# A graph network on one core: the first pass over all nodes is taken apart and set beside other phases

**Profile.** One profiled execution on the slowest core, in us unless ns is written; L12 is line 12 of the kernel. 1 busy time (PEld: TensorE's weight loads), 2 busy tenths in 40 slices (PEclk: granted clock), 3 DMA queues, 4 the chain that ended last, 5 costly groups with the idle time before them and its releaser, 6 DMA issues. The chain is left out here.

```text
span 5577.6 us, 54547 instructions
## 1 busy us (share of the span) xinstructions
PE 3261.7 (58%) x10889; PEld 1795.3 (32%) x10894; DVE 3961.9 (71%) x13617; ACT 2262.3 (41%) x4484; POOL 2175.2 (39%) x2150
## 2 busy tenths in 40 slices
PE   4764444444537748758231444332333499999998
PEld 1224444444413424424121442221333233333332
DVE  5998888888837877778656454444655388888888
ACT  1335555555537734424264221001433244444443
POOL 3555555555416614234131425663777400000000
PEclk9995555555558868879555665555555699999999
DMA  2002222222223424233396983786333222222221
GB/s 102 1 14 62 77 77 77 70 78 76 68 56 100 107 52 61 55 45 68 59 213 140 212 179 78 84 80 93 85 95 98 72 70 73 73 68 72 70 73 47
DMA packets 595361, 457.33 MB, mean 82 GB/s; under 512 B 221275, under 2 KB 532941, under 8 KB 594674
## 3 DMA queue, kind: packets, MB, share of 16 engines
q1 hardware_dynamic: 531156, 332.15, 20.5%
q0 software_dynamic: 63872, 121.71, 14.5%
HBM read 244.45 MB, written 215.40 MB: 82 GB/s over the span
## 5 line engine op out<-in xcount | busy, mean ns | idle before, releaser
L1902 PE MATMUL last_ps_z<-k_w,last_at 128*128 128x512 f32 (+1 forms) x1580 | 882.0, 640 | 0.0
L1957 DVE SCALAR_TENSOR_TENSOR last_res<-last_z,last_gate,last_res 128x128 f32<-128x128 f32 x2765 | 775.5, 346 | 47.3 <-issue 3.0
L1925 ACT ACTIVATE last_z<-last_ps_z 128x1024 f32<-128x1024 f32 (+1 forms) x395 | 404.1, 1023 | 664.9 <-PE last_ps_z L1903 664.9
L1877 POOL DMA_DIRECT2D out<-last_res x79 | 42.7, 540 | 1114.5 <-DVEq L1960 1114.5
L749 POOL DMA_INDIRECT gat_g<-gat_out,gat_rec x200 | 214.2, 1071 | 446.6 <-DMA gat_rec<-records_d 397.9
L749 POOL DMA_INDIRECT gat_g<-in_x,gat_rec x200 | 208.3, 1041 | 257.0 <-DMA gat_rec<-records_d 201.7
L1811 PE MATMUL first_ps_t<-k_ident,first_row 128*128 128x128 f32 (+1 forms) x395 | 104.4, 430 | 343.9 <-ACTq L1768 343.9
L1903 PE MATMUL last_ps_z<-k_b3s,k_onesb 3*128 3x512 bf16 (+1 forms) x790 | 304.6, 386 | 0.0
L1902 PEld LDWEIGHTS last_ps_z<-k_w,last_at 128*128 128x128 f32 (+1 forms) x1580 | 234.3, 188 | 161.5 <-issue 161.5
L1903 PEld LDWEIGHTS last_ps_z<-k_b3s,k_onesb 3*128 3x128 bf16 (+1 forms) x790 | 71.8, 91 | 600.7 <-issue 600.7
L1341 POOL DMA_INDIRECT hop_g<-hop,hop_rec x200 | 198.3, 991 | 127.0 <-DMA hop_rec<-records_j 73.1
(11 more groups left out here) (385 smaller groups left out, 9296.2 us busy)
## 6 DMA issues: line engine op xcount, KB each, us to landing
node_rows<-first_row SPq DMA_DIRECT2D x78, 660.0 KB, 3.5
last_row<-node_rows SPq DMA_DIRECT2D x78, 660.0 KB, 4.0
first_x<-in_x SPq DMA_DIRECT2D x78, 320.0 KB, 4.2
out<-last_res POOLq DMA_DIRECT2D x78, 320.0 KB, 2.4
gat_out<-gat_orow SPq DMA_DIRECT2D x75, 256.0 KB
hop<-hop_orow SPq DMA_DIRECT2D x50, 256.0 KB, 3.1
gat_rec<-records_d SPq DMA_DIRECT2D x75, 96.0 KB, 2.6
x_src<-gat_g SPq DMA_DIRECT2D x25, 256.0 KB, 2.6
```

The lines of the kernel that those rows point to most:

```text
L1902: nc.tensor.matmul(ps_z[b][0:q, hs, :], at_[w][:, t, 0:q], K.w3[:, hs, :], start=True, stop=False)
L1925: nc.scalar.activation(z[w][0:q, t], ps_z[b][0:q], ACT.Relu).then_inc(s.zread[b], 1)
L1957: nc.vector.scalar_tensor_tensor(out=res[w][0:q, t, :], in0=z[w][0:q, t, k, :], scalar=gate[w][0:q, t, k:k + 1], in1=before, op0=ALU.mult, ...
```

**Starting point.**

| | us |
|---|---|
| median of three runs | 5564.79 |
| profiled execution: its time, its span | 5579.56, 5577.6 |
| PE busy | 3261.7 |
| DVE busy | 3961.9 |
| ACT busy | 2262.3 |
| POOL busy | 2175.2 |

**Reference program.**

```python
h = relu(layernorm(x)); x = x + gatv2_three_layers(h, edges, edge_attr)
h = relu(layernorm(x)); x = x + gcn(h, edges, weight) + bias     # with self loops
h = relu(layernorm(x)); x = x + lightgcn(h, edges, edge_weight)  # (h + 3 hops) / 4
h = relu(layernorm(x))
x = x + sum_k softmax(h @ W_dict + b_dict)[k] * relu(gcn_k(h) + b[k])   # 8 heads
```

**Modification.** The pass over the nodes becomes a pipeline of 98 groups of 512 rows (`dense_sp`, `dense_pe`, `dense_act`, `dense_dve`), each of ten stages, which other phases call between their own steps, in the order that `planned` lays down. 49 groups run beside the new phase `records`, 49 beside messages, update and the three hops, which get four steps of lag for it. The first norm is taken on transposed nodes: TensorE subtracts the mean by a product with `centre` and sums the squares by a product with `mean`; the scale is applied after the product with `weight`. The additions of a bias leave Pool for DVE and ACT. The records are made in two halves of 6,400 edges: all gathers of counts first, then all scatters. The self terms aren't stored any more: messages keep their scale and shift on the chip and the update makes them again from x. `x_src` and `x_dst` lie in DRAM with 2 KB for each partition. The hops are pipelined over chunks, and the GCN bias in the update is added by TensorE. `spread_u` takes the last flags from `nstart`.

```diff
+GN = 4
+XS = 7
...
+LAGS = 4
...
+def packed(dram, start):
+
+    c = start // CH
+    return dram[c * P:(c + 1) * P, :].rearrange("p (t d) -> p t d", t=T)
...
+def records(nc, K, a):
...
+        @block.gpsimd
+        def _(gp):
+            gp.wait_ge(s.s_idx, 1)
+            for n in range(steps):
+                if n < NB:
+                    for t in range(n * T, (n + 1) * T):
+                        for m in range(2):
+                            nc.gpsimd.indirect_dma_start(inf[:, m, t, :], None, K.info[:, :],
+                                                         bass.IndirectOffsetOnAxis(ap=idx[:, m, t:t + 1], axis=0)
+                                                         ).then_inc((s.s_inf0, s.s_inf1)[t // HALF], 16)
+                else:
+                    for t in range((n - NB) * T, (n - NB + 1) * T):
+                        if t % HALF == 0:
+                            gp.wait_ge(s.s_made, t // HALF + 1)
+                        if t == 0:
+                            gp.wait_ge(s.s_ea, 32)
+                        nc.gpsimd.indirect_dma_start(K.recd[:, :], bass.IndirectOffsetOnAxis(ap=pos[:, 0, t:t + 1], axis=0),
+                                                     rec[:, t, :], None).then_inc(s.s_sent, 16)
+                        nc.gpsimd.indirect_dma_start(K.recj[:, :], bass.IndirectOffsetOnAxis(ap=pos[:, 1, t:t + 1], axis=0),
+                                                     recj[:, t, :], None).then_inc(s.s_sent, 16)
+            gp.wait_ge(s.s_sent, K.NT * 32)
...
+            for n in range(steps):
+                for half in (0, 1):
+                    if n == NB // 2 * (half + 1):
+                        act.wait_ge(s.s_arg, half + 1)
+                        nc.scalar.activation(root[:], arg[:], ACT.Sqrt).then_inc(s.s_root, 1)
+                for k in K.plan["rec"][n]:
+                    dense_act(nc, act, K, K.dense, k)
...
+            for n in range(steps):
+                for half in (0, 1):
+                    if n == NB // 2 * (half + 1):
+                        make(half)
+                for k in K.plan["rec"][n]:
+                    dense_dve(nc, v, K, K.dense, k)
 
...
+def chunk_steps(eng, K, lag, body, at=None, work=None):
...
-    for n in range(K.NCH + lag):
-        body(n, n % SLOTS, stages(n, n % SLOTS, True))
+    for n in range(K.NCH + (LAGS if work else lag)):
+        if n < K.NCH + lag:
+            body(n, n % SLOTS, stages(n, n % SLOTS, True))
+        if work:
+            for k in K.plan[at][n]:
+                work(k)
 
...
-                    sp.dma_start(rows_of(K.xs, at), g[w][:, 0:T, :]).then_inc(s.keep[w], 16)
-                    sp.dma_start(rows_of(K.xd, at), g[w][:, T:2 * T, :]).then_inc(s.keep[w], 16)
...
-                    sp.dma_start(rows_of(K.vs, at), h[w][:, T:2 * T, :]).then_inc(s.sv[w], 16)
-                    sp.dma_start(rows_of(K.vd, at), h[w][:, 2 * T:3 * T, :]).then_inc(s.sv[w], 16)
+                    sp.dma_start(packed(K.xs, at), x[w][:, 0:T, :]).then_inc(s.stx[w], 16)
+                    sp.dma_start(packed(K.xd, at), x[w][:, T:2 * T, :]).then_inc(s.stx[w], 16)
                     sp.wait_ge(s.s_row, c + 1)
                     sp.dma_start(rows_of(K.tabu, at), urow[w][:]).then_inc(s.st[w], 16)
...
-                    act.wait_ge(s.sv[w], 32 * turn(c, w))
-                    for k in range(3):
-                        for t in range(T):
-                            nc.scalar.activation(h[w][:, k * T + t, :], x[w][:, (0, 0, T)[k] + t, :], ACT.Relu,
-                                                 bias=sh[:, k * T + t:k * T + t + 1],
-                                                 scale=sc[:, k * T + t:k * T + t + 1])
+                    if c >= 2:
+                        act.wait_ge(s.s_tm, c - 1)
+                    for t in range(T):
+                        nc.scalar.activation(h[c % 2][:, t, :], x[w][:, t, :], ACT.Relu,
+                                             bias=sh[:, t:t + 1], scale=sc[:, t:t + 1])
                     nc.scalar.drain().then_inc(s.s_h, 1)
...
-                        last = nc.tensor.matmul(ps_y[:, T + t, :], ydt[:, t, :], K.w1[:], start=True, stop=True)
+                    for t in range(2 * T):
+                        y = yst if t < T else ydt
+                        nc.tensor.matmul(ps_y[:, t, :], y[:, t % T, :], K.w1[:], start=True, stop=False)
+                        last = nc.tensor.matmul(ps_y[:, t, :], K.onesb[0:3, 0:P], K.b1s[:], start=False, stop=True)
                     last.then_inc(s.s_mm, 1)
 
...
                     nc.scalar.activation(L.sd[:], L.var[:], ACT.Sqrt).then_inc(s.s_sd, 1)
+                if c1:
+                    c, w, at = c1
+                    act.wait_ge(s.ld[w], turn(c, w) * 32 + 32)
+                    if c >= 2:
+                        act.wait_ge(s.s_xp, c - 1)
+                    for k in range(2):
+                        for t in range(T):
+                            j = c * T + t
+                            nc.scalar.activation(vv[c % 2][:, k * T + t, :], x[w][:, k * T + t, :], ACT.Relu,
+                                                 bias=K.selfsh[:, k, j:j + 1], scale=K.selfsc[:, k, j:j + 1])
+                    nc.scalar.drain().then_inc(s.s_v, 1)
+                if c3:
+                    c, w, at = c3
...
-            chunk_steps(v, K, 3, body)
+
+            chunk_steps(v, K, 3, body, "upd", lambda k: dense_dve(nc, v, K, K.dense, k))
 
...
-                        g[u][:, t, :], None, source[:, :],
-                        bass.IndirectOffsetOnAxis(ap=rec[u][:].bitcast(I32)[:, t, word:word + 1], axis=0)
-                    ).then_inc(s.gat[u], 16)
-
-            ahead(gp, K, gathers)
+            def body(n, u, stage):
+                if c := stage(0):
+                    c, w, at = c
+                    gp.wait_ge(s.rec[w], turn(c, w) * 16 + 16)
+                    for t in range(T):
+                        nc.gpsimd.indirect_dma_start(
+                            g[w][:, t, :], None, source[:, :],
...
                     cols = es[:, 1:CH + 1] if n < 2 else ac[:]
                     for t in range(T):
                         last = nc.tensor.transpose(ps_o[:, t, :], cols[:, t * P:(t + 1) * P], K.ident[:])
                     last.then_inc(s.s_tr, 1)
+                if c := stage(1):
+                    c, w, at = c
+                    pe.wait_ge(s.s_m, c + 1)
+                    pe.wait_ge(s.s_sum, c)
+                    for t in range(T):
+                        last = nc.tensor.transpose(ps_m[:, t, :], m[:, t, :], K.ident[0:P, 0:P])
+                    last.then_inc(s.s_tm, 1)
+
...
+                    v.wait_ge(s.gat[w], turn(c, w) * (16 * T) + 16 * T)
+                    v.wait_ge(s.rec[w], turn(c, w) * 16 + 16)
+                    v.wait_ge(s.s_tm, c)
+                    nc.vector.tensor_tensor(m[:], g[w][:], rec[w][:, :, J_W:J_W + 1].to_broadcast((P, T, D)), ALU.mult)
+                    nc.vector.drain().then_inc(s.s_m, 1)
+
...
+def group(K, G, i):
+
+    if not 0 <= i < G.count:
+        return None
+    at = (G.first + i) * GN * D
+    return i, min(D, (K.N - at) // GN), at
+
+
+def group_rows(dram, q, at):
+
+    return dram[at:at + q * GN, :].rearrange("(p t) d -> p t d", t=GN)
+
+
+def dense_sp(sp, K, G, k):
+
+    s = G.s
+    if g := group(K, G, k - 10):
+        i, q, at = g
+        sp.wait_ge(s.row, i + 1)
+        sp.dma_start(group_rows(K.rows, q, at), G.row[i % RS][0:q]).then_inc(s.st[i % RS], 16)
+        if i == G.count - 1:
+            for u in range(min(RS, G.count)):
+                sp.wait_ge(s.st[u], 16 * len(range(u, G.count, RS)))
+    if g := group(K, G, k):
+        i, q, at = g
+        if i >= XS:
+            sp.wait_ge(s.x3, i - XS + 1)
+        sp.dma_start(G.x[i % XS][0:q], group_rows(K.x, q, at)).then_inc(s.ld[i % XS], 16)
+
...
+def dense_pe(nc, pe, K, G, k):
+
+    s = G.s
+    if g := group(K, G, k - 1):
+        i, q, at = g
+        pe.wait_ge(s.ld[i % XS], 16 * (i // XS + 1))
+        pe.wait_ge(s.x1, i)
+        if i >= 7:
+            pe.wait_ge(s.h3t, i - 6)
+        for t in range(GN):
+            last = nc.tensor.transpose(G.ps_a[:, t, 0:q], G.x[i % XS][0:q, t, :], K.ident[0:q, 0:q])
+        last.then_inc(s.t1, 1)
+    if g := group(K, G, k - 2):
+        i, q, at = g
+        pe.wait_ge(s.x1, i + 1)
+        pe.wait_ge(s.hs, i)
+        nc.tensor.matmul(G.ps_b[:, :, 0:q], K.centre[:], G.x1t[:, :, 0:q], start=True, stop=True).then_inc(s.c1, 1)
+    if g := group(K, G, k - 8):
+        i, q, at = g
+        pe.wait_ge(s.h3t, i + 1)
+        pe.wait_ge(s.row, i)
+        for t in range(GN):
+            last = nc.tensor.matmul(G.ps_v[0:q, t, 0:HEADS], G.h3t[:, t, 0:q], K.wd[:], start=True, stop=True)
+        last.then_inc(s.lg, 1)
+    if g := group(K, G, k - 3):
+        i, q, at = g
+        pe.wait_ge(s.hs, i + 1)
+        pe.wait_ge(s.sd0, i)
+        for t in range(GN):
```

(285 more changed lines are left out.)

439 lines of the change are left out of this document (129 added, 310 removed).

**Estimate beforehand.** The prediction took Pool's transfers to bound the records' window and DMA or Pool the phases after it: 5565 - 595 + 25 = 4995 us, less some 20 us for pipelining the hops, 4975 us, range 4820 to 5120.

**Effect.** The edit cost 8.8% of the run time.

| | us | ratio to before, 95% interval |
|---|---|---|
| before, median | 5564.19 | |
| after, median of four runs | 6053.28 (6052.8 to 6063.22) | 1.0882 [1.0863, 1.0901] |
| span of the profiled execution | 6050.8, before 5577.6 | |

A forecast was written before the change was run, and what follows sets the result against it.

The forecast's parts named there:

- The records' window: Records with half of the pass: Pool's 400 transfers take about 530 us, DVE's half fits below; window shrinks by about 595 us.
- Messages, update and hops: Other half of the pass put into these phases: they end near even, 1090 to about 1115 us.
- The slower end that was named: Whole kernel: the pass's waits add nearly their whole old step, 98 groups at 11.4 us; about 6055 us, chance 0.03 slower.
- The phases from the gates on: Tail of the kernel from the gates on: its time stays as before.
- The messages: Messages phase, bound by DMA at share 1.00: dropped self terms and longer x packets save about 25 us.
- The update: Update phase, bound by DMA at share 0.96: dropped self terms and longer x packets save about 25 us.
- the prediction's 12 us a step: Stand-alone pass before: DVE busy 931 of 1140 us over 79 steps of five tiles, some 12 us each.

**Why the prediction was wrong.**

**The main cause.** Every step of the new pass is one ring through three engines: DVE 7.1 us, then TensorE 5.6 us, then ScalarE 5.5 us, and DVE begins the next step only after that, 18.5 us a step in which each engine works for about a third to a half. The ring is closed by waits on buffers that have a single copy, chiefly DVE's wait to write the last norm's scale until ScalarE has used the scale of the group before, and TensorE's wait to write the logits' PSUM until DVE has read those of the group before. With the scale in two buffers alone the kernel took 5743 us in place of 6053; with DVE's reading of the logits moved to the start of its step alone, 5551 us; with both, 5337 us, 0.959 of the kernel before. In these kernels the engines do the same work on the pass, and nothing but buffers and order was changed, so the slowdown of 489 us comes from the order and the buffers of the steps. TensorE's clock isn't its cause: with the scale in two buffers it was granted 0.54 beside the records, as before that edit, and the step still fell from 18.0 to 15.2 us.

**The records' window: the step that failed.** It was taken as bound by Pool, 400 transfers at 1.25 us, about 530 us, since DVE's half of the pass, 49 groups at 7.5 us, would fit below. Both sizes were right: Pool was done some 600 us into the window even with a wait of 86 us in its middle, and DVE's work is 7.1 us a step. But work of 7.1 us a step isn't a step of 7.1 us. Groups followed at 18.0 us, so the pass ended the window, over 300 us after Pool: its last addition began at 1337 us, and at 1545 us before. The window gave 208 us in place of 595. With both waits cut Pool was done after 518 us, at 933 us, and the pass still ended after it, at 1007 us. The diff shows the waits that make the ring, and they were not followed from one step to the next.

**Messages, update and hops: the larger miss.** The forecast was 1090 to 1115 us, since the pass's 90 us of DVE work a phase would fit, or nearly fit, into the time in which DVE stood idle there. Measured from DVE's first instruction of the messages to its first of the gates, this stretch went from 1158 to 1825 us. With the whole pass moved beside the records it took 1141 us, so the phases themselves aren't to blame, and half of the pass costs 684 us there, 14.0 us a group of the ring's 18. That is the price of one instruction stream for each engine: a pass step stands between two chunks of a hop, and DVE, which carries the hop's chain, waited 11.36 us inside the pass step for ScalarE before it could return. With both waits cut, the price is (1442.5 - 1141.1) / 49 = 6.2 us a group, and in one step of the first hop DVE came back after 8.7 us in place of 18.9. So the idle time of DVE in these phases didn't take the pass for nothing even then: the stretch took 1442.5 us where it took 1158 before, and this is some 280 of the 362 us by which the kernel with both waits cut, 5337 us, misses the forecast of 4975. The ring explains the slowdown; that the gain without it was 227 us and not 590 is mostly due to this step.

**The slower end that was named.** The prediction gave 6055 us for the case that the pass's dependent waits, in order between those of the host phases, add nearly their whole old step; that mechanism is what came, but it got a chance of 3%. That its 6055 us lies 2 us from the measured 6053 is luck, for two errors cancel. Beside the records it added Pool's 500 us and 49 old steps of 11.4 us, 1059 us in all, where the window took 927 us: the step is longer, 18 us, but Pool works inside it. Beside the other phases it added 559 us for 49 groups, where they cost 684.

**The sizes that were right.** The phases from the gates on stayed (1678 and 1686 us). The messages did gain, 44 us without the pass; which of their edits did it, the dropped self terms with ScalarE's work for them or the longer packets, wasn't told apart. The update did not: DMA's share fell from 0.96 to 0.62, but TensorE became busy 33 of 40 us, with 200 new products for the bias that take 57 us in all, and the update took 43 us more without the pass. That these products are the whole of the 43 us isn't shown.

**What the wait protects.** The wait of TensorE for DVE's reading can't simply be dropped: its next logits go into the columns that DVE has yet to read. The means lie in the same PSUM tensor, and for their sake the early reading got two waits of its own. The Trainium skill, in "PSUM — Partial Sum Buffer", section "PSUM bank collisions raise a hardware error", says that two engines must not use the same bank and quarter of the partitions at once, even at different addresses. No run here shows that. The Trainium skill, in "Perfetto Trace Analysis", section "Optimizing Tensor Performance", advises to rotate independent groups of products through different banks so that their reading overlaps the next products; here the reading was moved ahead in the same bank, to the same end, and the spacing fell from 18.0 to 12.5 us. A second bank for the logits wasn't tried.

**What to carry to other kernels.**

A pipeline of many stages in one loop body runs at the length of its longest ring of waits, not at its busiest engine: follow each wait of a step, "for the group before" above all, from engine to engine until it returns, and add the work on the way. If all engines show low busy shares and each waits for the next, look for single buffers, if only of a few bytes, and for a read that stands late in one engine's order only by habit. Before a pipeline is put between the steps of another, measure its step alone: each engine has one order, so the host pays for waits inside it, here 14.0 of a step's 18 us.

**What the hardware showed besides.**

The granted clock of TensorE stayed near its lower level of 1.2 GHz through the pass: 0.50 in the stand-alone pass, 0.54 in the records' window of after. With both waits cut and TensorE busier (402 of 610 us in place of 433 of 915) it was 0.61, and in some steps eight products took 1.03 us in place of 1.85. In two steps that follow each other, the one with the means' products in 1.03 us took 10.0 us, the one with 1.84 us 11.9 us. So the clock is at least part of why the spacing of 11.3 us went below the 12.8 us of the ring, which was worked out from the slow products.

In the kernel before, a small DVE instruction of the norms (the shift, 128x5 elements) took 3306 and 2917 ns on average in two of the first norm's three buffers, 1236 ns in one of the second's, and 166 to 213 ns in the others. The timeline shows what it met there (start us, us):

```profile
700.70 3.38 DVE L650 SCALAR_TENSOR_TENSOR first_ln00shift<-first_ln00mv,first_ln00rstd 128x5 f32<-128x5 f32 x1
701.01 1.55 POOL L1678 TENSOR_TENSOR first_xb<-first_x,first_b 128x640 f32<-128x640 f32 x1
702.50 1.55 POOL L1685 TENSOR_TENSOR first_xa<-first_x,k_b2row 128x640 f32<-128x640 f32 x1
...
708.13 1.53 POOL L1678 TENSOR_TENSOR first_xb<-first_x,first_b 128x640 f32<-128x640 f32 x1 [4.08 <-DVEq L1724]
708.41 1.28 DVE L650 SCALAR_TENSOR_TENSOR first_ln12shift<-first_ln12mv,first_ln12rstd 128x5 f32<-128x5 f32 x1
```

The instruction ends when Pool's additions end, at 704.1 and at 709.7 us. In the whole pass all 75 that took over 0.5 us end within 0.04 us of the end of one of Pool's additions, and none of the 161 short ones overlaps one. So DVE was held by Pool there, for some 180 of its 931 busy us, which the prediction's 12 us a step counts as work. After, where Pool adds nothing beside the pass, the same instruction on 128x4 takes 163 ns in the median.
